# Group statistics from a pivot mean of the first 24 units, and another order of ScalarE's last step

## What was changed

Each half's statistics are aggregated in two parts, the first 24 units and the last 8. The group mean of the first part becomes a pivot; each part's channel means and variances are taken about it, and TensorE averages both columns of a part in one matmul. The parts are joined with weights 24/32 and 8/32, and the variance is the joined second moment minus the square of the joined offset. On TensorE the first part's two matmuls of half 0 stand ahead of the unread passes (matmuls whose result nobody reads), and those of half 1 stand among the early projections. The second move by VectorE is put ahead of unit 22 instead of unit 26, the first ahead of unit 13 instead of 14. In the last turns ScalarE moves step 63 out of PSUM ahead of step 62's squares, and the roots of the pair before come after them.

```diff
-MOVED_BY_VECTOR = {4: 14, 9: 26}
+MOVED_BY_VECTOR = {4: 13, 9: 22}
+FIRST_UNITS = 24
+FIRST_SHARE = FIRST_UNITS / UNITS
...
-                act.wait_ge(group_sum, 2 * a + 2)
-                nc.scalar.activation(x_scale[:, a:a + 1], small[:, 2 + a:3 + a], ACT.Sqrt,
-                                     scale=1.0 / Y_SCALE ** 2, bias=gn_eps[:, 0:1]).then_inc(std_ready, 1)
+                act.wait_ge(var_ready, a + 1)
+                nc.scalar.activation(x_scale[:, a:a + 1], minus_var[:, a:a + 1], ACT.Sqrt,
+                                     scale=-1.0 / Y_SCALE ** 2, bias=gn_eps[:, 0:1]).then_inc(std_ready, 1)
...
                 if w == STEPS - 2:
-                    roots_of_two(w // 2 - 1)
+                    for tiles in LAST_TILES:
+                        move_last(tiles)
                 squares(w)
-                if w >= 2 and w % 2 == 0 and w < STEPS - 2:
+                if w >= 2 and w % 2 == 0:
                     roots_of_two(w // 2 - 1)
                 for q in jobs_at(w):
                     high(q)
-            for tiles in LAST_TILES:
-                move_last(tiles)
...
-            def channel_stats(a):
-                dve.wait_ge(stats_done, UNITS * (a + 1))
-                dve.bn_aggr(chan[:, a, :], stats[:, a, :, :]).then_inc(chan_ready, 1)
-
-            def group_mean(a):
-                c = slice(a, a + 1)
-                dve.wait_ge(group_sum, 2 * a + 1)
-                own(dve.tensor_copy(gmean[:, c], small[:, c]))
-                own(dve.tensor_tensor(dev[:, c], chan[:, a, 0:1], gmean[:, c], ALU.subtract))
-                dve.scalar_tensor_tensor(dev2[:, c], dev[:, c], dev[:, c], chan[:, a, 1:2], ALU.mult,
-                                         ALU.add).then_inc(dev_ready, 1)
+            def channel_stats(a, part):
+                units = slice(0, FIRST_UNITS) if part == 0 else slice(FIRST_UNITS, UNITS)
+                dve.wait_ge(stats_done, UNITS * a + units.stop)
+                dve.bn_aggr(chan[:, a, part, :], stats[:, a, units, :]).then_inc(chan_ready, 1)
+
+            def take_pivot(a):
+                dve.wait_ge(group_sum, 3 * a + 1)
+                own(dve.tensor_copy(pivot[:, a:a + 1], pivot_sum(a)))
+
+            def about_pivot(a, part):
+                dve.wait_ge(chan_ready, 2 * a + part + 1)
+                own(dve.tensor_tensor(about[:, a, part, 0:1], chan[:, a, part, 0:1], pivot[:, a:a + 1],
+                                      ALU.subtract))
+                dve.scalar_tensor_tensor(about[:, a, part, 1:2], about[:, a, part, 0:1], about[:, a, part, 0:1],
+                                         chan[:, a, part, 1:2], ALU.mult, ALU.add).then_inc(about_ready, 1)
+
+            def keep_first_share(a):
+                dve.wait_ge(group_sum, 3 * a + 2)
+                own(dve.tensor_scalar(first_share[:, a, :], share_sums(a, 0), FIRST_SHARE, None, ALU.mult))
+
+            def group_variance(a):
+                dve.wait_ge(group_sum, 3 * a + 3)
+                own(dve.scalar_tensor_tensor(both_shares[:, a, :], share_sums(a, 1), 1.0 - FIRST_SHARE,
+                                             first_share[:, a, :], ALU.mult, ALU.add))
+                offset = both_shares[:, a, 0:1]
+                dve.scalar_tensor_tensor(minus_var[:, a:a + 1], offset, offset, both_shares[:, a, 1:2],
+                                         ALU.mult, ALU.subtract).then_inc(var_ready, 1)
+                own(dve.tensor_tensor(gmean[:, a:a + 1], pivot[:, a:a + 1], offset, ALU.add))
...
-            unit_stats(0, range(16, UNITS))
-            channel_stats(0)
-            group_mean(0)
+            unit_stats(0, range(16, FIRST_UNITS))
+            channel_stats(0, 0)
+            unit_stats(0, range(FIRST_UNITS, FIRST_UNITS + 2))
+            take_pivot(0)
+            about_pivot(0, 0)
+            unit_stats(0, range(FIRST_UNITS + 2, UNITS - 2))
+            keep_first_share(0)
+            unit_stats(0, range(UNITS - 2, UNITS))
+            channel_stats(0, 1)
+            about_pivot(0, 1)
+            group_variance(0)
             group_scale(0)
...
-            unit_stats(1, range(done, UNITS))
-            channel_stats(1)
-            group_mean(1)
+            unit_stats(1, range(done, FIRST_UNITS))
+            channel_stats(1, 0)
+            unit_stats(1, range(FIRST_UNITS, FIRST_UNITS + 4))
+            take_pivot(1)
+            about_pivot(1, 0)
+            unit_stats(1, range(FIRST_UNITS + 4, UNITS - 1))
+            keep_first_share(1)
+            unit_stats(1, range(UNITS - 1, UNITS))
+            channel_stats(1, 1)
+            about_pivot(1, 1)
+            group_variance(1)
             group_scale(1)
...
-            for left, count in ((15, 3), (12, 4), (9, 4), (6, 2)):
+            sum_pivot(0)
+            sum_share(0, 0)
+            pe.wait_ge(setup_hi, 3)
+            pe.wait_ge(setup_lo, 2)
+            unread(5)
+            for left, count in ((4, 3), (2, 4)):
                 pe.wait_ge(stats_done, UNITS - left)
                 unread(count)
-            mean_over_group(0)
-            unread(3)
-            square_over_group(0)
+            sum_share(0, 1)
             unread(10)
-            for e in range(EARLY - 2):
+            for e in range(EARLY):
                 project_early(e)
-            mean_over_group(1)
-            project_early(EARLY - 2)
-            square_over_group(1)
-            project_early(EARLY - 1)
+                if e == EARLY - 5:
+                    sum_pivot(1)
+                if e == EARLY - 3:
+                    sum_share(1, 0)
+                if e == EARLY - 2:
+                    sum_share(1, 1)
             project_held(0)
```

More of the change, by code:

```diff
@@ L153, in build @@
         stats = sb("stats", [P, HALVES, UNITS, 6], fp32)
-        chan = sb("chan", [P, HALVES, 2], fp32)
-        dev = sb("dev", [P, HALVES], fp32)
-        dev2 = sb("dev2", [P, HALVES], fp32)
+        chan = sb("chan", [P, HALVES, 2, 2], fp32)
+        about = sb("about", [P, HALVES, 2, 2], fp32)
+        pivot = sb("pivot", [P, HALVES], fp32)
+        first_share = sb("first_share", [P, HALVES, 2], fp32)
+        both_shares = sb("both_shares", [P, HALVES, 2], fp32)
+        minus_var = sb("minus_var", [P, HALVES], fp32)
         gn_eps = sb("gn_eps", [P, 1], fp32)
@@ L283, in build @@
         chan_ready = sem("chan_ready")
-        dev_ready = sem("dev_ready")
+        about_ready = sem("about_ready")
+        var_ready = sem("var_ready")
         group_sum = sem("group_sum")
@@ L375, in squares_at, with pivot_sum, share_sums @@
             return sq[:, i * GT * KV:(i + 1) * GT * KV]
+        def pivot_sum(a):
+            return small[:, 8 + a:9 + a]
+        def share_sums(a, part):
+            i = 12 + 4 * a + 2 * part
+            return small[:, i:i + 2]
         def out_parts(k):
@@ L1008, in _, with sum_pivot, sum_share @@
             pe.matmul(small[:, 256:256 + 32], ones, spread, start=True, stop=True).then_inc(setup_amax, 1)
-            pe.wait_ge(setup_hi, 3)
-            pe.wait_ge(setup_lo, 2)
-            def mean_over_group(a):
+            def sum_pivot(a):
                 if a == 0:
                     pe.wait_ge(blocks_made, 3)
[L1015 to L1020, removed]
+                pe.wait_ge(chan_ready, 2 * a + 1)
+                pe.matmul(pivot_sum(a), avg, chan[:, a, 0, 0:1], start=True, stop=True).then_inc(group_sum, 1)
+            def sum_share(a, part):
+                pe.wait_ge(about_ready, 2 * a + part + 1)
+                pe.matmul(share_sums(a, part), avg, about[:, a, part, :], start=True, stop=True)\
+                  .then_inc(group_sum, 1)
             def project(o, u, half_step, t, a, first, last):
```

## The computation

```python
x = x + conv(_gn(x), w_qkv, b_qkv, kln_w, kln_b, vln_w, vln_b)      # x: 8 x 256 x 128 x 128, fp32

def _gn(v, G=32, eps=1e-5):                    # 32 groups of 8 channels
    g = v.reshape(B, G, C // G, H, W)
    m = mean(g, (2, 3, 4)); s = var(g, (2, 3, 4))
    return ((g - m) / sqrt(s + eps)).reshape(v.shape)

def conv(x, w_qkv, b_qkv, ...):                # n = h*w tokens, 16 heads of 16
    q, k, v = split(einsum('bchw,oc->bhwo', x, w_qkv) + b_qkv)
    k, v = layernorm(k), layernorm(v)          # over the 16 of a head
    kv = einsum('bnhd,bnhe->bhde', k, v) / n
    return einsum('bnhd,bhde->bnhe', q, kv)    # back to b, c, h, w
```

## The kernel as it stood

| | us |
|---|---|
| device time, median of 3 (lowest to highest) | 328.32 (327.99 to 328.43) |
| the profiled execution's own time | 329.02 |
| its span, slowest core (core 1) | 327.3 |
| spans of all cores | 324.4 to 327.3 |
| busy: TensorE / VectorE / ScalarE / GpSimd | 305.8 / 212.4 / 220.7 / 179.5 |

### One profiled run, no edit

One profiled execution on the slowest core, in us unless ns is written; L12 is line 12 of the kernel. 1 busy time (PEld: TensorE's weight loads), 2 busy tenths in 40 slices (PEclk: granted clock), 3 DMA queues, 4 the chain that ended last, 5 costly groups with the idle time before them and its releaser, 6 DMA issues.

```text
span 327.3 us, 8113 instructions; the slowest of 8 cores (324.4 to 327.3 us)
## 1 busy us (share of the span) xinstructions
PE 305.8 (93%) x3416; PEld 157.7 (48%) x3416; DVE 212.4 (65%) x284; ACT 220.7 (67%) x328; POOL 179.5 (55%) x220
## 2 busy tenths in 40 slices
PE   7971799799999999999999999999899999999996
PEld 7820344354554555555555455554464444444443
DVE  0599699959989999999999999989730000000000
ACT  1032098789979789798986988965416656656655
POOL 4217188327999989999897998996500000000000
PEclk9655899999999999999999999999999999999999
DMA  6999999200202222022220220000005555555555
GB/s 150 295 333 319 329 312 340 84 2 0 66 3 66 68 64 65 6 67 66 66 64 5 66 66 3 4 3 2 2 34 197 211 203 193 213 207 193 208 210 193
DMA packets 17149, 40.73 MB, mean 124 GB/s; under 512 B 2256, under 2 KB 3288, under 8 KB 17112
## 3 DMA queue, kind: packets, MB, share of 16 engines
q1 hardware_dynamic: 16352, 39.77, 36.0%
q10 hardware_dynamic: 760, 0.44, 0.6%
HBM read 23.42 MB, written 16.78 MB: 123 GB/s over the span
## 4 chain that ended last, share of the span: by engine, by line
POOL 35%; PE 27%; DVE 16%; DMA 9%; ACT 4%; SPq 4%; issue 4%; DVEq 0%; ACTq 0%
POOL kv L514 14%; POOL xw L495 8%; DMA xw<-in_x 6%; POOL early L495 6%; PE prod L1108 5%; PE prod L1107 5%; PE prod L1112 5%; DVE stats L739 4%; DVE sigma L837 4%; SPq L404 4%; POOL kv L502 3%; POOL sig_kv L506 3%; PE blend L1107 3%; PE blend L1108 3%; PE blend L1112 3%
## 5 line engine op out<-in xcount | busy, mean ns | idle before, releaser
L647 ACT ACTIVATE sq<-kv 128x960 f32<-128x960 f32 (+1 forms) x65 | 64.0, 986 | 21.6 <-DVE kv L831 21.1
L837 DVE TENSOR_REDUCE sigma<-sq 128x64 f32<-128x960 f32 (+1 forms) x65 | 73.0, 1125 | 0.0
L514 POOL TENSOR_TENSOR kv<-kv,sig_kv 128x512 f32<-128x512 f32 x62 | 65.6, 1061 | 8.4 <-DVE sig_kv L844 8.4
L495 POOL TENSOR_TENSOR xw<-ys,xw 128x512 f16<-128x512 f32 (+1 forms) x41 | 47.1, 1150 | 22.5 <-ACT xw L617 14.9
L669 ACT ACTIVATE kv<-prod,shift,out_scale 128x512 f32<-128x512 f32 (+1 forms) x42 | 32.3, 772 | 21.3 <-PE prod L1112 21.3
L1026 PE MATMUL prod<-w_hi,xw 128*128 128x480 f16 x112 | 41.2, 367 | 0.6 <-POOL early L495 0.6
L1028 PE MATMUL prod<-w_hi,xw 128*128 128x480 f16 x112 | 41.0, 366 | 0.0
L1027 PE MATMUL prod<-w_lo,xw 128*128 128x480 f16 x112 | 41.0, 366 | 0.0
L831 DVE TENSOR_TENSOR kv<-prod,bias 128x960 f32<-128x960 f32 x31 | 35.1, 1131 | 0.5 <-PE prod L1028 0.4
L739 DVE BATCH_NORM_STATS2 stats<-xw 128x6 f32<-128x512 f32 x41 | 25.6, 681 | 11.8 <-DMA xw<-in_x 11.8
L611 ACT ACTIVATE ys<-xw,y_shift,y_scale 128x512 f32<-128x512 f32 x38 | 30.3, 801 | 0.0
(11 more groups left out here) (206 smaller groups left out, 573.0 us busy)
## 6 DMA issues: line engine op xcount, KB each, us to landing
out<-kv SPq DMA_DIRECT2D x63, 256.0 KB, 2.0
xw<-in_x SPq DMA_DIRECT2D x20, 512.0 KB, 18.5
early<-in_x SPq DMA_DIRECT2D x11, 512.0 KB, 3.7
kv<-in_x SPq DMA_DIRECT2D x10, 512.0 KB, 19.9
kv<-in_x SPq DMA_DIRECT2D x3, 256.0 KB, 8.9
early<-in_w_qkv SPq DMA_DIRECT2D x1, 384.0 KB, 7.1
early<-in_w_qkv ACTq DMA_DIRECT2D x1, 384.0 KB, 7.7
xw<-in_x SPq DMA_DIRECT2D x1, 256.0 KB, 21.6
```

What stands on the lines that cost most here:

```text
L495: nc.gpsimd.tensor_tensor(y_lo(u, a)[:, tok], ys[:, q % YS, tok], y_hi(u, a)[:, tok], ALU.subtract).then_inc(split_ready, 1)
L514: nc.gpsimd.tensor_tensor(v, v, sig_kv[:, s % SIGS, :, :, None].to_broadcast([P, GT, HEADS, D]), ALU.mult).then_inc(v_scaled, 1)
L647: nc.scalar.activation(squares_at(s).rearrange("p (t h j) -> p t h j", t=GT, j=J)[:, tiles, :, :], kv[:, s % KVS, tiles, :, 0:J], ACT.Squa ...
L837: dve.tensor_reduce(sigma[:, s % SIGS, tiles, :], squares_at(s).rearrange("p (t h j) -> p t h j", t=GT, j=J)[:, tiles, :, :], AX.X, ALU.ad ...
```

## Forecast, written ahead of the run

Half 1's scale was taken to set the time, with 64 steps behind it paced by GpSimd and ScalarE. Little of half 0's gain passing, half 1 netting about zero and the end nothing gave 328.2 us, range 327.3 to 329.0.

## Measured

Change in run time: +1.2%.

The changed kernel is slower: the ratio to the kernel before, timed beside it, is 1.0115 (95% interval 1.008 to 1.0149). The executions behind it took 332.06, 332.88 and 333.51 us, against a median of 328.75 us before. The profiled execution took 332.06 us.

A forecast was written before the change was run, and what follows sets the result against it.

The forecast's parts named there:

- about 1.5 us of small work: Half 0, between its last units: mostly hidden by a 0.94 us load wait; its scale comes 0.3 to 0.5 us earlier.
- Half 1's statistics run against the loads: Half 1: VectorE still waited 0.28 us for a load at 58.25, so little of half 0's gain reaches the end.
- In half 1 about 0.8 us are saved and 0.5 to 0.9 us paid: Half 1: shorter tail to the reciprocal, 2.52 to about 1.7 us, against later last aggregation; net about zero.
- The early move: Half 1: VectorE's earlier move of a projection fills its 0.28 us wait for a load.
- Four short operations: Half 1, on busy VectorE ahead of the last aggregation: about 0.8 us in all.
- The prices of the aggregations: Half 1: about 0.8 us for the first 24 units, about 0.3 us at the end instead of 1.02.
- The 64 steps only shift, and nothing is gained at the end: Behind half 1's scale: steps paced by GpSimd and ScalarE shift with it; ScalarE's new order gains nothing.
- VectorE's added work in half 1 is not paid back: Half 1, slower side: kernel ends at about 329.1 us; slower by over 0.2% given 0.22.
- the later unread passes leave TensorE's clock low longer: TensorE, alternative slower side: kernel ends at about 329.1 us; slower by over 0.2% given 0.22.

## Looking back

### Why the prediction was wrong

It forecast 328.2 us and no change, with a range of 327.3 to 329.0; the kernel took 332 to 333.5 us, 1.0115 times the time before. The main cause is the order in which the new small work meets the other engines, not its amount: in half 1 VectorE waits 1.13 us for a projection that it moves too early, and two of its one-column operations lose 1.30 us to GpSimd operations under way. With VectorE's second move of a projection out of PSUM put ahead of unit 24 instead of 22, the short operations placed where GpSimd is idle or given an operand in PSUM, and five unread passes put ahead of an average, the same scheme took 329.59 us against 329.72 for the kernel before, a ratio of 0.9995 (0.998 to 1.001).

**Half 0: about 1.5 us of small work, mostly hidden by a wait for a load, so that its scale comes 0.3 to 0.5 us earlier.** Wrong: it came about 1.1 us later (the reciprocal that makes it at 40.17 against 39.12 us, medians of the cores). From the end of half 0's unit 15 to the end of its last, unit 31, VectorE needs 12.55 us on every core, 10.3 us before where it did not wait for a load: 2.2 us of work, not 1.5. The missing part is one operation on a single column that takes 1.08 us instead of 0.22, as it begins 0.13 us after a GpSimd operation begins and ends 0.02 us after that one ends. The Trainium skill, page SBUF — State Buffer, section Who interferes with whom, states that a VectorE instruction with two inputs in SBUF contends with a GpSimd instruction that reads SBUF, and that the ports which the two engines share are an exclusive lock. The trace agrees: 1.08, 1.02 and 0.66 us with GpSimd running and 0.22 and 0.16 without; and so does the kernel in which the variance has an operand in PSUM, 0.22 us with GpSimd running against 1.05 with both in SBUF. Removing this alone would not have helped half 0: with the operation moved to where GpSimd is idle, VectorE's stretch fell to 11.69 us (1.4 us of work, near the forecast), but the tail from unit 31 to the reciprocal grew from 2.58 to 4.2 us, because the unread passes had been put behind the first part's average and took 4.96 us at the lower clock (granted 0.50) ahead of the last one. With five of them in front of that average, and an operand in PSUM, the tail was 2.38 us; some 0.4 us of this gain is a reciprocal that follows its root sooner, for a reason not tried.

**Half 1's statistics run against the loads, so little of half 0's shift reaches the end.** Wrong, and read from the wrong core. The page shows the slowest core, and only there did the loads hold half 1 up for long (28.13 us between the two reciprocals that make the halves' scales); on the other seven it was 26.6 to 27.1. There VectorE and the order on TensorE set the stretch, and every microsecond added counts. The load waits in half 0 were slack of another kind: the two cores that were latest at the end of unit 15 (26.0 and 25.8 us) had less of them to sit out, and took 10.35 and 10.86 us to unit 31 where the median core took 11.0. With 12.55 us on every core and no wait left, a late core stays late, and the slowest core sets the time.

**In half 1 about 0.8 us are saved and 0.5 to 0.9 us paid, a net of about zero.** Wrong: the stretch from half 0's reciprocal to half 1's grew by 2.53 us, from 26.67 to 29.20. The term that failed is what is paid. The early move was to fill a wait of 0.28 us; instead VectorE waits 1.13 us for the projection that it moves. Four short operations were priced at about 0.8 us in all; two of them took 1.02 and 0.66 us behind GpSimd, 0.80 and 0.50 us more than elsewhere. These three make 2.43 us, so what the prediction did count came out near its net of zero. With the move put ahead of unit 24, it waits for nothing and the operations fall clear of GpSimd: 29.20 became 27.75 us, and in these a third operation caught by GpSimd still cost 0.83 us. The prices of the aggregations were right: 0.80 and 0.37 us, forecast 0.8 and 0.3.

**The 64 steps only shift, and nothing is gained at the end.** Right, apart from the clock of the next step: from VectorE's first bias addition in them to the end it is 255.4 to 256.0 us on every core of both kernels, and from the roots of the last full pair to the first product with the folded matrix 10.51 us on the slowest core of both. That ScalarE is one of the two engines that pace these steps the profile before does not bear out: of the chain of work that ended last it gives GpSimd 35% and ScalarE 4%.

**On the other side: VectorE's added work in half 1 is not paid back, or the later unread passes leave TensorE's clock low longer, 329.1 us.** The first is what happened, mis-sized. The second happened and cost little: from 36 to 41 us core 1 was granted 0.75, against 1.00 before, but half 0's tail stayed within 0.4 us of its shortest on every core. The clock that cost time fell at another place than I named, behind a new gap of 1.9 us at half 1's last average: 1.15 us on five of eight cores, where that first bias addition began 4.91 us after half 1's reciprocal, against 3.25 us where the clock held. Eight unread passes in the gap kept the clock up and brought the rest behind half 1's scale from 260.4 to 259.3 us, while 29.20 us between the scales stayed, and the kernel took 332.84 us; so the clock is the smaller part.

Added up from the medians of the cores: 1.5 less 0.4 us in half 0, 2.5 us in half 1, 0.8 us behind it, less 0.2 us from the start, is 4.2 to 4.3 us; the spans differ by 4.3 (325.4 and 329.7).

Open: what part of the total each of the four edits of the kernel that took 329.59 us brings by itself was read from stretches, not timed apart. And in half 0 of the change the reciprocal starts 0.52 us after ScalarE's root ends, 0.04 us before and 0.12 us in the kernel that took 329.59 us; the cause was not tried.

### What to carry to other kernels

Price a small VectorE operation by what GpSimd does at that instant, not by its own duration: with two operands in SBUF it can take as long as the GpSimd operation it meets, and a shift of a microsecond moves the collision to the next operation, so give one operand a home in PSUM rather than only another place in the order. Work put into an engine's waits can take away slack that late cores were using; look at all the cores, since the page is that of the slowest and its waits may be its own. When a matmul that waits for another engine is put ahead of filler passes, the filler starts late too and can hold up what comes behind it.

### What the runs showed of the hardware

The hold-up hits operations of one column: 0.22 us became 1.01 to 1.09 us on all eight cores, in both halves. Each lasted until 0.01 to 0.02 us after the GpSimd operation that had begun before it; one that began 0.04 us ahead of GpSimd's kept its 0.16 us. Statistics with one input from SBUF ran at their usual 0.61 us each beside GpSimd's operations.

The granted clock fell on some cores and not on others behind nearly the same gap. Core 1 of the change stood still for 1.91 us and fell to 0.57; core 4 kept 1.00 after this wait:

```profile
67.18 0.38 PE L1060 MATMUL small<-about,tab 128*128 128x2 f32 x2 [1.92 <-DVE about L766]
```

What decides between the two no run here shows.
